# Cross-attention with a quantized feed-forward block: zeroing by DMA copies, weight preparation moved, attention's maxima in PSUM bank 7, output bias added on POOL

### Which function is being tuned?

```python
xn = layernorm(x)
q = xn @ Wq;  k, v = split(ctx @ Wkv, 2)          # 2048 tokens x 256 each
q, k = axial_rope(q, pos), axial_rope(k, pos)     # sine and cosine tables of the positions
w = softmax(q @ k.T / sqrt(8))                    # per sequence and head, 64 x 64
x = x + (w @ v) @ Wout + bout
xq = clip(round(layernorm(x) / s1), -8, 7)        # 4-bit fake quantization
W1q, W2q = clip(round(W / (max|W| / 7)), -8, 7)   # scale of each weight: its own largest magnitude
h = relu(xq @ W1q.T + b1);  hq = clip(round(h / s2), 0, 15)
out = x + hq @ W2q.T + b2                         # FFN of 1024
```

### Which lines change?

The zero rows of `qk` come from nine SBUF-to-SBUF copies of one quarter that ACT still clears (two clears in place of eight). `w2` is loaded right behind the first zero copies instead of last, its maximum is taken by DVE ahead of the first products, its scale after group 0, its first rounding by ACT after group 1 and its second after step 1. The staging buffers of groups 1 to 3 lie in a re-laid `xT` and in `hl_buf`, the second `q_st` in the upper part of the table buffer. The transposed maxima go to bank 7 instead of bank 1, and their transpose stands behind the first half of attend; ACT copies them after the first high part. `bout` is broadcast to all partitions and added to `x_sb` by POOL.

```diff
-    bout = sb("bout", [1, DIM])
-    boutp = sb("boutp", [1, 3, DIM], bf16)
-    bout_rows = sb("bout_rows", [P, DIM], bf16)
+    bout = sb("bout", [P, DIM])
...
-        (q_st0[:, :], hl_or_h[:, 0:TRIPLES * CHUNK])))
+        (q_st0[:, :], trig_or_ffn[:, 4 * WIDE:4 * WIDE + TRIPLES * CHUNK // 2].bitcast(f16))))
+    xT_stage = [proj_or_probs[:, c * 2 * WIDE:(c + 1) * 2 * WIDE].bitcast(f16) for c in range(NWIDE)]
...
         hl_buf,
-        w2_stage,
-        [proj_or_probs[:, i * TOK:i * TOK + 2 * WIDE].bitcast(f16) for i in range(2)],
-        w2_stage)]
+        (xT_stage[1], xT_stage[0]),
+        (xT_stage[2], hl_buf[1]),
+        (xT_stage[3], hl_buf[0]))]
...
+            def zero_around(array):
+                for j in range(3):
+                    for heads in (slice(0, TRIPLES * j), slice(TRIPLES * j + SHARE[j], HEADS)):
+                        if heads.stop > heads.start:
+                            sp.dma_start(qk[ROWS * j:ROWS * j + ROWS, array, 0, heads, :].rearrange("r h t -> r (h t)"),
+                                         qk[ROWS * j:ROWS * j + ROWS, 0, 1, heads, :].rearrange("r h t -> r (h t)")
+                                         ).then_inc(ld_zero, 16)
+            sp.wait_ge(zeros_ok, 2)
+            zero_around(0)
+            sp.dma_start(w2f.rearrange("p (k n) -> p k n", k=FT),
+                         t["w2"].rearrange("(k p) n -> p k n", p=P)).then_inc(ld_w2, 16)
+            zero_around(1)
+            sp.dma_start(qk[0:KROWS, 1, 1, :, :].rearrange("r h t -> r (h t)"),
+                         qk[0:KROWS, 0, 1, :, :].rearrange("r h t -> r (h t)")).then_inc(ld_zero, 16)
...
             store_scratch(0)
+            sp.wait_ge(ld_zero, ZEROED)
...
             store_scratch(1)
-            sp.wait_ge(zeros_ok, 6)
+            sp.wait_ge(scr_ok[1], STORES)
             load_max_k(1, 1)
             store_scratch(2)
-            sp.wait_ge(pad_ok, 4)
-            load_max_q(1, 1)
-            store_scratch(3)
...
             load_v(0, 0)
+            store_scratch(3)
+            sp.wait_ge(pad_ok, 6)
+            load_max_q(1, 1)
             load_main(1, 1)
             sp.wait_ge(prod_half, 4 * NWIDE)
             sp.dma_start(w1f.rearrange("p (k n) -> p k n", k=KD),
                          t["w1"].rearrange("(k p) n -> p k n", p=P)).then_inc(ld_wf, 16)
...
-            sp.dma_start(w2f.rearrange("p (k n) -> p k n", k=FT),
-                         t["w2"].rearrange("(k p) n -> p k n", p=P)).then_inc(ld_w2, 16)
...
+            def add_bias(it, ph):
+                p = 4 * it + ph
+                xt = x_sb[:, ds(p, 1), :].rearrange("p o d -> p (o d)")
+                nc.gpsimd.tensor_tensor(xt, xt, bout[:, :], ALU.add).then_inc(xb_ok, 1)
...
                 for j in range(4):
                     low_part(*lagged(it, j, 2))
+                    add_bias(*lagged(it, j, 2))
...
-            for i in (2, 3):
-                clear_part(i)
+            for i in range(2):
+                part = qk[:, 0, 1, i * HEADS // 2:(i + 1) * HEADS // 2, :].rearrange("p h t -> p (h t)").bitcast(f32)
+                nc.scalar.activation(part, zero[:, 0:1].to_broadcast([P, HEADS * CHUNK // 4]), ACT.Copy
+                                     ).then_inc(zeros_ok, 1)
...
-            for i in (0, 1, 6):
-                clear_part(i)
             for n in range(NWIDE):
                 high_part(n, 1)
...
                 high_part(n, 0)
-                if n < 3:
-                    clear_part((7, 4, 5)[n])
...
+                if n == 1:
+                    act.wait_ge(isw_ok[1], 1)
+                    nc.scalar.activation(w2f[:, :], w2f[:, :], ACT.Identity, scale=ISW[:, 1:2], bias=rnd[:, 0:1]
+                                         ).then_inc(wr_ok, 1)
             def weight_round():
-                act.wait_ge(isw_ok, 2)
-                nc.scalar.activation(w2f[:, :], w2f[:, :], ACT.Identity, scale=ISW[:, 1:2], bias=rnd[:, 0:1]
-                                     ).then_inc(wr_ok, 1)
...
                 if l:
                     exps(*l, (0,))
+                    high_probs(*l, (0,))
                 if m:
                     max_copy(*m)
-                if l:
-                    high_probs(*l, (0,))
...
-                if isinstance(it, int) and it == 0 and j == 3:
+                if isinstance(it, int) and it == 0 and j == 1:
                     weight_round()
...
             variance(1, WT, TILES, TILES, var_ok)
+            weight_max(1)
             dve.wait_ge(tab_sb, 8)
             for n in range(NWIDE):
...
+                if n == 0:
+                    weight_scale(1)
...
                 if isinstance(it, int) and it == 0:
-                    if j == 0:
-                        dve.wait_ge(ld_bout, 16)
-                        three_parts(bout[:, :], boutp, bout_ok)
                     if j == 1:
                         weight_max(0)
                     if j == 2:
                         weight_scale(0)
                         weight_round()
+                    if j == 3:
                         weight_clip(0)
-                        weight_max(1)
-                    if j == 3:
-                        weight_scale(1)
+                        weight_clip(1)
                         biases()
...
             def max_transpose(it, ph):
                 p = 4 * it + ph
                 pe.wait_ge(s_nat, p + 1)
-                T.transpose(ps[0:HEADS, 1, 0:P], nmax_h[:, ph % 2, 0:HEADS], ident[:, :]).then_inc(m_ps, 1)
+                if not (isinstance(it, int) and p < 4):
+                    pe.wait_ge(x1_ok, p - 3)
+                T.transpose(ps[0:HEADS, 7, DIM:DIM + P], nmax_h[:, ph % 2, 0:HEADS], ident[:, :]).then_inc(m_ps, 1)
...
+                if not isinstance(it, int) or p + 4 <= TILES:
+                    pe.wait_ge(m_sb, p + 4)
                 for e in range(2):
-                    T.matmul(ps[:, 7, 0:DIM], oT[:, e, :, :].rearrange("p s q -> p (s q)"), wo[:, e, :],
-                             start=(e == 0), stop=False)
-                ins = T.matmul(ps[:, 7, 0:DIM], ones3[:, :], bout_rows[:, :], start=False, stop=True)
+                    ins = T.matmul(ps[:, 7, 0:DIM], oT[:, e, :, :].rearrange("p s q -> p (s q)"), wo[:, e, :],
+                                   start=(e == 0), stop=(e == 1))
...
                 if l:
                     logits(*l, 0)
+                if not tail:
+                    max_logits(it, j, 0)
+                if a:
+                    if isinstance(it, int) and it == 0 and j == 3:
+                        pe.wait_ge(wma_ok[0], 1)
+                    attend(*a, 0)
                 if m:
                     max_transpose(*m)
-                if not tail:
-                    max_logits(it, j, 0)
-                if isinstance(it, int) and it == 0 and j in (2, 3):
-                    weight_max_row(j - 2)
-                if a:
-                    attend(*a, 0)
...
                     max_logits(it, j, 3)
+                if isinstance(it, int) and it == 0 and j == 2:
+                    weight_max_row(0)
```

More of the change, by code:

```diff
@@ L108, in _build @@
     xln = xln_or_v[:, 0:WT * DIM].rearrange("p (n d) -> p n d", n=WT)
-    xT = proj_or_probs[:, :].rearrange("p (k t) -> p k t", k=KD)
+    xT = proj_or_probs[:, :].rearrange("p (c k t) -> p c k t", c=NWIDE, k=KD)
     prod = prod_or_out[:, :].rearrange("p (i t) -> p i t", i=4)
@@ L121, in _build @@
         (k_st0[:, :], prod_or_out[:, 0:TRIPLES * CHUNK // 2].bitcast(f16)),
-        (q_st0[:, :], hl_or_h[:, 0:TRIPLES * CHUNK])))
-    w2_stage = [w2f[:, i * 2 * WIDE:(i + 1) * 2 * WIDE].bitcast(f16) for i in range(2)]
+        (q_st0[:, :], trig_or_ffn[:, 4 * WIDE:4 * WIDE + TRIPLES * CHUNK // 2].bitcast(f16))))
+    xT_stage = [proj_or_probs[:, c * 2 * WIDE:(c + 1) * 2 * WIDE].bitcast(f16) for c in range(NWIDE)]
     hl = [[b.rearrange("p (a e t) -> p a e t", a=2, e=2) for b in pair] for pair in (
         hl_buf,
-        w2_stage,
-        [proj_or_probs[:, i * TOK:i * TOK + 2 * WIDE].bitcast(f16) for i in range(2)],
-        w2_stage)]
+        (xT_stage[1], xT_stage[0]),
+        (xT_stage[2], hl_buf[1]),
+        (xT_stage[3], hl_buf[0]))]
     nmax = sb("nmax", [P, 2, 3 * TRIPLES])
@@ L194, in _build @@
     scr_ok = [sem(f"scr{n}_ok") for n in range(NWIDE)]
-    zero_ok, zeros_ok = sem("zero_ok"), sem("zeros_ok")
+    zero_ok, zeros_ok, ld_zero = sem("zero_ok"), sem("zeros_ok"), sem("ld_zero")
     rows_ok, r2_zero = sem("rows_ok"), sem("r2_zero")
@@ L207, in _build @@
     wo_ps, x1_ok = sem("wo_ps"), sem("x1_ok")
-    bout_ok, ld_bout, ld_rows = sem("bout_ok"), sem("ld_bout"), sem("ld_rows")
-    wm_ok, wm_ps, wma_ok, isw_ok, wr_ok, w1r_ok, w1u_ok, w2u_ok, wq_ok, bu_ok = (
-        sem(n) for n in ("wm_ok", "wm_ps", "wma_ok", "isw_ok", "wr_ok", "w1r_ok", "w1u_ok", "w2u_ok", "wq_ok", "bu_ok"))
+    xb_ok, ld_bout = sem("xb_ok"), sem("ld_bout")
+    wm_ok, wm_ps, wma_ok, isw_ok = ([sem(f"{n}{i}") for i in (1, 2)] for n in ("wm_ok", "wm_ps", "wma_ok", "isw_ok"))
```

(71 more changed lines are left out.)

19 lines of the change are left out of this document (2 added, 17 removed).

### What does the profiler show before the change?

The page is one execution under the profiler, slowest core; times in us unless marked ns, Lnnn a source line. Parts: engine busy times, 40 slices in busy tenths (PEclk is TensorE's granted clock), DMA queues, the critical chain, the costliest instruction groups (busy, mean ns, idle before and its releaser), DMA issues.

```text
span 250.2 us, 5904 instructions
## 1 busy us (share of the span) xinstructions
PE 179.3 (72%) x2110; PEld 121.9 (49%) x2114; DVE 165.0 (66%) x342; ACT 161.8 (65%) x255; POOL 128.6 (51%) x118
## 2 busy tenths in 40 slices
PE   0696969884151042576989799999998669799994
PEld 0172436361130041454667576667766437376663
DVE  2684758595690069794678587878889496767342
ACT  5757898763331024178778688888888553978850
POOL 1495539977831008054677577777788666100000
PEclk9999899979555555555999999999999855999999
DMA  6940016799999970303749594959570000011213
GB/s 148 345 154 0 1 50 191 181 196 341 290 252 298 273 208 2 89 3 84 141 113 207 97 194 96 206 108 205 116 157 16 0 3 0 0 45 42 83 47 126
DMA packets 35562, 31.95 MB, mean 128 GB/s; under 512 B 6206, under 2 KB 32728, under 8 KB 35544
## 3 DMA queue, kind: packets, MB, share of 16 engines
q1 hardware_dynamic: 35124, 31.48, 50.5%
q10 hardware_dynamic: 420, 0.24, 0.3%
HBM read 18.73 MB, written 10.49 MB: 117 GB/s over the span
## 4 chain that ended last, share of the span: by engine, by line
PE 23%; DVE 20%; POOL 16%; ACT 16%; issue 13%; SPq 5%; DMA 4%; ACTq 1%; POOLq 0%; DVEq 0%
POOL proj_or_probs L480 9%; PE ps L1119 5%; PE ps L1226 5%; POOL rot_or_w L439 5%; ACT qk L517 4%; DVE nmax L848 3%; DMA trig_or_ffn<-in_w 3%; ACT trig_or_ffn L669 3%; DVE prod_or_out L809 3%; PE ps L1214 2%; PE ps L1094 2%; PE ps L1079 2%; DVE o_buf L871 2%; DVE wmax L759 2%; ACT xln_or_v L543 2%
## 5 line engine op out<-in xcount | busy, mean ns | idle before, releaser
L480 POOL TENSOR_TENSOR proj_or_probs<-ctx_or_p,proj_or_probs 128x512 f16<-128x512 f32 x64 | 75.0, 1173 | 58.6 <-ACT proj_or_probs L611 57.4
L599 ACT ACTIVATE ctx_or_p<-ps 128x512 f32<-128x512 f32 x64 | 38.0, 593 | 43.4 <-PE ps L1094 42.5
L848 DVE TENSOR_REDUCE nmax<-ps 128x8 f32<-128x512 f32 x64 | 43.7, 690 | 19.1 <-PE ps L1079 18.3
L611 ACT ACTIVATE proj_or_probs<-ctx_or_p 128x512 f16<-128x512 f32 x64 | 40.3, 629 | 2.2 <-ACT mrow L619 0.7
L439 POOL TENSOR_TENSOR rot_or_w<-prod_or_out 128x512 f32<-128x512 f32 x16 | 22.0, 1395 | 13.2 <-DVE prod_or_out L809 12.9
L1119 PE MATMUL ps<-xln_or_v,proj_or_probs 128*128 128x36 f16 x768 | 25.5, 183 | 0.1
L1119 PEld LDWEIGHTS ps<-xln_or_v,proj_or_probs 128*128 128x128 f16 x768 | 22.6, 99 | 3.5 <-issue 0.7
L1079 PE MATMUL ps<-qk,q_st 96*64 96x192 f16 (+2 forms) x208 | 14.5, 262 | 12.7 <-DVE nmax L848 9.6
L809 DVE TENSOR_TENSOR prod_or_out<-ps,trig_or_ffn 128x512 f32<-128x512 f32 x32 | 19.9, 682 | 4.9 <-ACT trig_or_ffn L563 3.3
L1143 PE MATMUL ps<-wo,o_buf 128*128 128x256 f32 x64 | 20.8, 454 | 0.0
L1034 PE MATMUL ps<-proj_or_probs,proj_w_or_b 128*128 128x512 f32 x32 | 16.2, 655 | 4.1 <-ACT proj_or_probs L534 2.5
(11 more groups left out here) (141 smaller groups left out, 338.5 us busy)
## 6 DMA issues: line engine op xcount, KB each, us to landing
qk_scr<-w2f SPq DMA_DIRECT2D x12, 256.0 KB, 3.3
qk<-qk_scr SPq DMA_DIRECT2D x16, 176.0 KB, 3.6
xln_or_v<-v_all SPq DMA_DIRECT2D x16, 144.0 KB, 3.2
out_y<-prod_or_out SPq DMA_DIRECT2D x8, 256.0 KB, 2.1
x_sb<-in_x SPq DMA_DIRECT2D x1, 1536.0 KB, 9.3
qk_scr<-hl_or_h SPq DMA_DIRECT2D x6, 256.0 KB, 2.5
qk_scr<-proj_or_probs SPq DMA_DIRECT2D x6, 256.0 KB, 3.4
qk<-qk_scr SPq DMA_DIRECT2D x16, 88.0 KB, 4.7
```

The lines of the kernel that those rows point to most:

```text
L480: nc.gpsimd.tensor_tensor(p_lo[:, ph % 2, cols], p32[:, g, :], p_hi[:, ph % 2, cols], ALU.subtract).then_inc(plo_ok, 1)
L599: nc.scalar.activation(p32[:, g, :], ps[:, 2 + g % 2, :], ACT.Exp, scale=SM_SCALE).then_inc(exp_ok, 1)
L611: nc.scalar.activation(p_hi[:, ph % 2, 512 * g:512 * g + 512], p32[:, g, :], ACT.Copy).then_inc(phi_ok, 1)
L848: V.tensor_reduce(nmax[:, ph % 2, HG * g:HG * g + HG], ps[:, g % 2, :].rearrange("p (h k) -> p h k", k=SEQ), AX.X, ALU.max, negate=True).t ...
```

### How long did it take before?

| | us |
|---|---|
| median of 3 runs | 252.89 (252.25 to 254.82) |
| the profiled execution | 251.96, its span 250.2 |
| busy: PE / DVE / ACT / POOL | 179.3 / 165.0 / 161.8 / 128.6 |
| chain that ended last, by engine | PE 23%, DVE 20%, POOL 16%, ACT 16%, issue 13% |

### What was predicted before the run?

Bounds: the front's chain of products, rotations, high parts and ACT's zeroing; then DMA and DVE's wait for `w1`; PE in the loop. Savings of 2.5, 5.5 and 4 us sum to 12 from 252.9: 241 us, range 233 to 250.

### What happened to the run time?

The kernel now needs 3.1% more time.

The kernel after takes 258.86 us (median of 4 runs, 258.05 to 260.15) against 252.57 us before: the ratio is 1.0308, its 95% interval 1.0246 to 1.0371. It is slower by 3%, where 241 us was forecast. The profiled execution took 258.05 us, its span is 256.3 (before: 251.96 and 250.2). Executions of one kernel differ by up to about 3%, so each ratio and its interval compare only the faster ones of both kernels, and the trace of the kernel with the transpose put back is of a slower one.

A forecast was written before the change was run, and what follows sets the result against it.

The forecast's parts named there:

- The loop: Loop of 13 tiles: PE, the fullest engine, loses 0.6 us a tile; with the row later, 0.3 us counted, 4 us saved.
- The strongest case against: Loop: later maxima's row holds every step's logits 0.6 us net, 8 us; zero copies eat front's gain; 255 us, within-1% chance 0.07.
- POOL's addition: Loop: POOL gains an addition of half a low part's columns, estimated 0.65 us on 4.63 us, which still fits.
- The first four steps: Behind `w1`: DVE loses the second maximum (2.21 us), a scale and a clip, ACT a 2.08 us rounding; 5.5 us saved.
- The front: Up to `w1`: clears holding the chain 5.40 us go, partly offset by `w2`'s maximum, ACT's rounding and DMA; 2.5 us saved.

### Why was the prediction wrong?

The main cause of the 3% is in the steady loop, where each step works one tile. There the maxima of the logits are transposed by PE, copied by ACT and sent by a small DMA (the row) to where the next step's logits read them; the load of the next q stands behind that row in SP's program. The change moved the transpose behind the first half of attend and ACT's copy behind the first high part. Row and q load then started later in a step that also became shorter, so that PE waits for them at the next step's start, and its clock drops. From the first to the twelfth residual (DVE's addition that ends a tile's attention) these waits grew from 2.5 to 9.5 us, the mean granted clock fell from 1.00 to 0.86, and the eleven steps took 77.2 us where they took 68.4. With the transpose and the copy of the maxima alone put back, the waits were 0.9 us, the last nine steps took 55.1 us (55.9 before the change, 64.3 after it), and the kernel 0.9992 times the one before (0.9905 to 1.0079), where the whole change gives 1.0308. Transpose and copy were not put back one at a time; in the step that was followed, the row left 0.76 us later, 0.43 of it by the transpose and 0.33 by the copy.

**The loop (forecast 4 us less, measured 8.8 more).** The step that failed is "in the loop PE is the fullest engine ... PE loses a bias matmul of 0.27 us and a wait of 0.33 us". A busy share was taken for the limit. The steps of the kernel before are set by a ring of waits: attend, normalise, the last reductions of the maxima, their reordering, their transpose, the next maxima, attend. The bias matmul lies beside it: without that matmul the kernel before took 0.9983 times its time (0.9915 to 1.0050), with undisturbed steps of 5.96 us as they were. The transpose does lie in the ring, and moving it was worth something: with transpose and copy put back such steps took 6.03 us, with them moved 5.4 to 5.7 us wherever PE neither waited nor ran at the lower clock. But the same move tightened a second loop that had little to spare. The row left 2.54 us into a step instead of 1.78, the q load 3.28 instead of 2.51, and in the step that was followed that load needed 4.21 us to its matmul, for the last 1.67 of which PE stood idle. The five steps with such a wait took 6.8 to 10.6 us. The prediction did say that the row leaves later, and let this only halve the gain, from 0.6 to 0.3 us a tile.

**The strongest case against (forecast 255 us).** It had the later row hold every step's logits by 0.6 us, 8 us in all, near the 8.8 that the loop lost; its 255 us lies within 1% of the time before, a band that got a chance of 0.07. The time that the row and the load behind it have until the next step was never set beside the time that they need. Its mechanism was half right, and that the size agrees is partly luck: the waits came in five of eleven steps, at 1.4 to 3.2 us each and with a lower clock behind most of them, and the steps between were shorter than before. PE waited mostly for q, which stands behind the row in SP's program. With q issued ahead of the row PE waited for the row instead (9.5 us, kernel 260.2 us), and with q ahead and every second row issued from ACT's queue it still did (8.9 us, 259.0 us): the row then shares the DMA engines with bulk loads, and one took 6.90 us until its logits began. So neither the order of SP's program nor the issuing queue is the cause by itself. How much of such a wait is the late start and how much the bulk loads in flight was not separated, and another placing of the bulk loads was not tried.

**POOL's addition.** The forecast of 0.65 us a tile was near (0.73), and that it fits held: with the addition left out the loop took 78.4 us.

**The first four steps (forecast 5.5 us less, measured 7.7 less).** The trace agrees with the mechanism: there is no second maximum behind that of `w1`, no rounding of `w2` on ACT in the fourth step, and the logits of tile 0 begin at 85.44 us, ahead of the maximum of `w1`, where they began at 91.44, behind it. What each of the three is worth was not measured.

**The front (forecast 2.5 us less, measured 5.4 more to the maximum of `w1`).** The step that failed is "DVE now waits for `w2` and takes its maximum, 2.21 us, ahead of the first products": the maximum was priced, the wait was not. `w2` landed 13.28 us after its issue, among zero copies that fill the DMA engines (mean busy share 1.05 from 11 to 36 us, 0.18 before). DVE waited 7.1 us and began the products at 29.23 us instead of 23.18. Of the 5.4 us, 2.8 are a later issue of `w1` and 2.6 its slower landing. With `w2` loaded ahead of the zero copies the products began at 24.87 us, `w1` was issued as early as before (81.20 beside 81.40 us), and its maximum still began at 91.71 us, 10.5 us after the issue where it had been 7.3. So the wait can explain the later issue, which in the five traces that have this front unchanged was at 82.47 to 84.86 us. The slower landing is in those five and in the one with `w2` ahead (9.9 to 12.1 us from issue to maximum; in two traces with the front as it was before, 7.0 and 7.3), and its cause stays open.

**The clock.** The forecast had none of it. Waits of 1.6 to 2.5 us were followed by matmuls at the lower level: the projection took 1.89 us for 1.13, at a granted clock of 0.50. From 152 to 188 us this repeats in every second step. The Trainium skill's page "TensorE: Matmul & The Clock Gate", section "HAM oscillation — how this bites in real kernels", describes a loop whose waits for DMA return the clock to its lower level before each burst; this loop agrees in kind. PE's busy time in the loop rose from 62.25 to 67.25 us although the bias matmuls are gone, and its idle time from 6.15 to 9.95 us, so more of the 8.8 us is matmuls at the lower clock than standing still. No run changed one without the other in the steady loop. Waits are not all that a low clock follows: with the transpose put back it was 0.57 over the first 16.4 us of the loop, in which PE waited for no DMA, and 0.50 in the stage ahead.

### What carries over to other kernels?

Before crediting a removed instruction, follow the chain of waits through one steady step: here a matmul that was not on that ring was worth nothing measurable, though its engine was busy for 62.25 of 68.4 us. Before moving an instruction to a later place, list what its result starts (here a small DMA, and a load queued behind it), and set the time left until the next use beside issue plus landing; the shorter step that the move is to bring shortens that time as well. A load moved into an idle stretch of DMA shares it with whatever else was moved there: price its landing, not only the instruction that waits for it.

### What did the hardware show that was not expected?

The row of maxima (8 KB within SBUF) landed in a median of 2.9 us in the loop before and 1.9 us in the loop after, so it was not slower there, only later; issued from ACT in the midst of bulk loads it took a median of 4.0 us, and 6.90 us to its use in one step. SP's issue of the three q loads took 2.14 and 2.37 us in two steps with bulk loads in flight, mostly 1.3 to 1.5 us otherwise. A 1.5 MB copy within SBUF landed 17.9 us after its issue with the other copies in flight. With the transpose and copy of the maxima put back, the mean granted clock was 0.57 over the first 16.4 us of the loop, though PE was busy for all of them; it had been 0.50 in the stage ahead of the loop.
